# A selective-scan kernel: B times delta x formed by TensorE from bf16 limbs instead of by VectorE from a broadcast

## The chip, the core and the metric

One NeuronCore of a Trainium2 chip runs the whole program. The metric is the device time of one execution in microseconds. The kernel before took 8270.7 us (median of 3 runs, 8266.28 to 8271.67).

## The reference

The program computes three state-space layers, then a GRU layer, then a mixture of eight experts, on 64 sequences of 750 steps with 64 channels. Only the first part matters here. Between layers, neighbouring steps are averaged, so the three layers have 750, 375 and 187 steps.

```python
def _ssm_layer(x, A_log, Dp, W_dbc, W_dt, b_dt):
    A = -jnp.exp(A_log)                                       # 64 channels x 64 states
    dbc = jnp.einsum('ble,ce->blc', x, W_dbc)
    delta, Bm, Cm = jnp.split(dbc, [DT_RANK, DT_RANK + N_STATE], axis=-1)
    delta = jax.nn.softplus(jnp.einsum('blr,er->ble', delta, W_dt) + b_dt)
    dA = jnp.exp(delta[..., None] * A)
    dBx = (delta * x)[..., None] * Bm[:, :, None, :]
    ...
    _, hs = jax.lax.associative_scan(combine, (dA, dBx), axis=1)   # h = dA * h_before + dBx
    y = jnp.einsum('blen,bln->ble', hs, Cm)
    return y + Dp * x
```

For each sequence and step, h is a matrix of 64 channels (e) by 64 states (n). The decay dA is exp(delta times A), and the addend dBx is the product of B (over n) and delta times x (over e).

## The kernel before

The 64 sequences are 32 pairs. The two sequences of a pair lie on the two halves of the 128 partitions, and the partition in a half is the state n. A chunk is 5 steps (T) of all 32 pairs, 160 columns, and the layers have 150, 75 and 38 chunks: 263 in all. The code calls one pass of the pipeline a period. In period p:

- GpSimd and VectorE do chunk p in ten slots, two for each step (half of the channels each). GpSimd multiplies the decay that already lies in `hb` by the state of the step before (line 266). VectorE multiplies the broadcast delta x in PSUM `psX` by B (line 298), then adds it to `hb` (line 303).
- TensorE and ScalarE make the decay of chunk p+1 in 24 steps (`GROUPS`). `delta_broadcast` (line 472) multiplies limbs of delta by limbs of A into `psD`; ScalarE takes the exponential into `hb` (line 402). `psD` has two buffers. A number in 32 bits is split into three bf16 limbs, and nine products of limbs stand for one product, so nine rows are contracted.
- `dx_broadcast` (line 419) copies delta x over the partitions into `psX` with a selecting matrix; `psX` has two buffers, one for each parity of the slot. It stands in TensorE's order at the steps `DX_STEPS`, before the delta matmuls of that step, and waits for the add of two slots earlier.
- `y_matmul` (line 485) contracts h of chunk p-1 with C into `psC`, at eight of the 24 steps; ScalarE evacuates it into `ysb` (line 410).
- For chunk p+2, TensorE projects x into `psS` (lines 456, 457; line 447 makes C of chunk p), ScalarE and VectorE form delta, delta x and the limbs `d3` (lines 368 to 386 and 322 to 331), and SyncE copies the limbs with nine DMAs into `row` (`rows_out`, line 192). TensorE reads `row` in the period after.
- SyncE also stores `ysb` in two halves of five DMAs (`store_y`, line 203).

Each engine has its own instruction list. GpSimd's first multiply of a chunk waits until all 24 exponentials of the chunk are there (line 261). In the layers 1 and 2, y of the layer before is read back, transposed (line 463) and averaged on VectorE at the end of the period (lines 309 and 315). The periods stand in a loop whose body is three periods, with some unrolled periods around each change of layer (`plan`, line 102). The GRU and the experts follow in `tail`.

## Time and profile before

| | |
|---|---|
| median of 3 runs | 8270.7 us |
| profiled execution | 8271.07 us |
| its span | 8269.1 us |
| TensorE busy (matmuls) | 7016.7 us, 85% |
| VectorE busy | 7342.6 us, 89% |
| ScalarE busy | 4738.7 us, 57% |
| GpSimd busy | 6187.3 us, 75% |
| mean granted TensorE clock | 0.57 of 2.4 GHz |

The busy shares are of the whole span. The state-space part goes from the start to about 7240 us, the rest is the GRU and the experts. Busy time of TensorE counts a matmul from its start to a modelled end, so matmuls that lie beside each other on different parts of the array are counted once, and the time a matmul needs to drain is counted too.

### The profile page before, as it was taken

What the parts mean: (1) busy time and instruction counts of PE and PEld (TensorE: products, weight loads), DVE (VectorE), ACT (ScalarE), POOL (GpSimd) and SP (SyncE); (2) the same over time, 40 slices, a digit from 0 to 9 for tenths busy, and PEclk for the clock granted to TensorE, in tenths of its full rate; (3) what the DMA queues carried; (4) which work ended last, traced back from release to release, by engine and by line L of the source; (5) the groups of instructions that cost most, each with busy time, mean ns of one, the idle gap of its engine ahead of it and who ended that gap; (6) DMA issues with size and microseconds to landing.
All of it is one profiled execution on the core that took longest, in us unless ns stands there. A gap on an engine that the chain in (4) does not pass through costs nothing. (4 is left out here: it accounts for less than half of the span.)

```text
span 8269.1 us, 154433 instructions
## 1 busy us (share of the span) xinstructions
PE 7016.7 (85%) x43998; PEld 2912.8 (35%) x43998; DVE 7342.6 (89%) x7888; ACT 4738.7 (57%) x10919; POOL 6187.3 (75%) x2676
## 2 busy tenths in 40 slices
PE   6888888888888888888888888888888888859979
PEld 2333333333333333333333333333333333236645
DVE  6999999999999999999999999999999999943358
ACT  5666666666666666666666666666666666523322
POOL 6888888888888888888888888888888888800000
PEclk9655555555555555555555555555555555565569
DMA  1101100100111011001111111111111111120000
GB/s 28 25 23 25 25 24 24 25 25 23 25 25 25 23 25 25 24 24 25 32 35 35 36 36 34 35 35 36 36 35 36 35 36 36 26 35 0 0 0 15
DMA packets 579385, 221.95 MB, mean 27 GB/s; under 512 B 361722, under 2 KB 579037, under 8 KB 579294
## 3 DMA queue, kind: packets, MB, share of 16 engines
q1 hardware_dynamic: 579294, 220.82, 10.7%
q8 instruction: 47, 0.77, 0.0%
q14 instruction: 44, 0.36, 0.0%
HBM read 56.87 MB, written 33.95 MB: 11 GB/s over the span
## 5 line engine op out<-in xcount | busy, mean ns | idle before, releaser
L266 POOL TENSOR_TENSOR h<-h 128x1024 f32<-128x1024 f32 x2624 | 6126.6, 2348 | 1031.8 <-DVE h L303 890.3
L402 ACT ACTIVATE h<-psD 128x480 f32<-128x480 f32 (+1 forms) x6312 | 3529.8, 589 | 2189.9 <-PE psD L482 2166.6
L303 DVE TENSOR_TENSOR h<-h,psX 128x1024 f32<-128x1024 f32 x2630 | 3211.2, 1221 | 298.6 <-POOL h L266 211.8
L482 PE MATMUL psD<-row,al 32*128 32x160 bf16 x16832 | 2835.1, 317 | 462.2 <-ACT h L402 429.3
L298 DVE TENSOR_TENSOR psX<-psX,bt 128x1024 f32<-128x1024 f32 x2630 | 3220.7, 1225 | 4.1 <-PE psX L425 4.1
L494 PE MATMUL psC<-h,cz 128*32 128x320 f32 x16832 | 2629.6, 717 | 5.2 <-DVE h L303 3.0
L482 PEld LDWEIGHTS psD<-row,al 32*128 32x128 bf16 x16832 | 1382.2, 116 | 2041.9 <-ACT h L402 1636.4
L425 PE MATMUL psX<-row,sel 32*128 32x512 bf16 x5260 | 1528.2, 577 | 543.9 <-DVE h L303 508.0
L425 PEld LDWEIGHTS psX<-row,sel 32*128 32x128 bf16 x5260 | 268.5, 98 | 2092.6 <-DVE h L303 1349.6
L494 PEld LDWEIGHTS psC<-h,cz 128*32 128x32 f32 x16832 | 414.7, 137 | 512.7 <-issue 359.5
L699 POOL TENSOR_TENSOR hT<-hx,hT 128x352 f32 (+1 forms) x17 | 15.7, 924 | 670.0 <-ACT hx L918 670.0
L410 ACT ACTIVATE ysb<-psC 128x320 f32<-128x320 f32 x1052 | 450.1, 428 | 29.2 <-PE psC L494 29.2
L769 DVE SCALAR_TENSOR_TENSOR nt<-rt,bank 64x64 f32<-64x64 f32 x187 | 39.8, 213 | 333.7 <-PE bank L1022 333.7
L456 PE MATMUL psS<-xin,wbd 128*128 128x160 f32 x526 | 237.2, 555 | 35.6 <-DMA xin<-xT_in 35.6
L368 ACT ACTIVATE zt<-psS,bd,wdt 128x160 f32<-128x160 f32 x263 | 127.5, 485 | 243.5 <-PE psS L457 243.5
L447 PE MATMUL psS<-xin,wbd 128*128 128x160 f32 x526 | 225.8, 531 | 17.2 <-DVE xprev L309 14.1
L706 POOL TENSOR_TENSOR hcp<-hT,xnT 128x512 f32 (+1 forms) x12 | 15.2, 1270 | 274.9 <-PE bank L1058 261.8
L349 ACT ACTIVATE xin<-xin 128x160 f32<-128x160 f32 x113 | 38.1, 337 | 302.1 <-DVE xin L315 302.1
L315 DVE TENSOR_TENSOR xin<-xprev 128x160 f32<-128x160 f32 x113 | 185.1, 1638 | 13.5
L361 ACT ACTIVATE cz<-psS 64x160 f32<-64x160 f32 x526 | 170.8, 325 | 42.2 <-PE psS L447 35.8
L457 PE MATMUL psS<-xin,wbd 128*128 128x160 f32 x526 | 194.8, 474 | 0.0
L904 ACT ACTIVATE rt<-bank 64x64 f32<-64x64 f32 x187 | 40.7, 218 | 261.5 <-PE bank L1021 261.5
(122 smaller groups left out, 4009.4 us busy)
## 6 DMA issues: line engine op xcount, KB each, us to landing
row<-d SPq DMA_DIRECT2D x789, 80.0 KB
row<-d SPq DMA_DIRECT2D x1578, 40.0 KB
y<-ysb SPq DMA_DIRECT2D x2630, 8.0 KB, 1.7
yld<-y SPq DMA_DIRECT2D x112, 160.0 KB, 2.4
xin<-xT_in SPq DMA_DIRECT2D x150, 80.0 KB, 1.8
xprev<-xT_in SPq DMA_DIRECT2D x75, 160.0 KB, 2.6
x<-xin SPq DMA_DIRECT2D x113, 80.0 KB, 2.2
xprev<-x SPq DMA_DIRECT2D x37, 160.0 KB, 2.5
```

The costliest lines, as they stand in the source:

```text
L266: nc.gpsimd.tensor_tensor(now, now, before, ALU.mult).then_inc(S["s_u"], 1)
L298: nc.vector.tensor_tensor(psX[:, s % 2], psX[:, s % 2], b_t, ALU.mult).then_inc(S["s_m"], 1)
L303: nc.vector.tensor_tensor(now, now, psX[:, s % 2].rearrange("p e n -> p n e"), ALU.add).then_inc(S["s_h"], 1)
L315: nc.vector.tensor_tensor(xin[k][:].rearrange("p (t n) -> p t n", t=T), pairs[:, 0:2 * T:2, :], pairs[:, 1:2 * T:2, :], ALU.add).then_inc( ...
L402: nc.scalar.activation(hb[ke][:, :, :, e0:e0 + ne].rearrange("p t n e -> p (t n) e"), psD[i % 2][:, 0:ne * COLS].rearrange("p (e c) -> p c ...
L410: nc.scalar.activation(ysb[:, g, :], psC[:, 0:T * HALF], ACT.Copy).then_inc(S["s_ev"], 1)
L425: last = nc.tensor.matmul(psX[:, s % 2, 16 * v:16 * v + 16, :], sel[r, :], row[k][r, :, 1, t * PAIRS:(t + 1) * PAIRS], start=True, stop=True)
L447: nc.tensor.matmul(psS[:, cone], wbd[:, 3 * ls[1] + 2, :], xin[k][:], start=True, stop=True).then_inc(S["s_cp"], 1)
L456: nc.tensor.matmul(psS[:, zone], wbd[:, 3 * l2, :], xin[kx][:], start=True, stop=True)
L457: nc.tensor.matmul(psS[:, bone], wbd[:, 3 * l2 + 1, :], xin[kx][:], start=True, stop=True).then_inc(S["s_zb"], 1)
L482: last = nc.tensor.matmul(psD[i % 2][:, v * COLS:(v + 1) * COLS], al[r, l, j + v, :], row[k][r, j + v, 0, :], start=True, stop=True)
L494: last = nc.tensor.matmul(psC[32 * j:32 * j + 32, 0:T * HALF], czv[:, 4 * g + j, 32 * h:32 * h + 32], hb[k][:, :, 8 * g + 2 * j + h, :], s ...
```

## The change

VectorE's multiply goes. TensorE forms the product itself: for each pair of sequences and each step, one matmul contracts nine rows, with the limbs of B as weights (64 states) and the limbs of delta x as the moving operand (64 channels). The add on VectorE then reads finished products from `psX`. GpSimd's multiplies keep their number and size; the code that would give VectorE a share of them is there, with `DV = 0`, so it does nothing.

- `products` replaces `dx_broadcast`: 32 matmuls of 64 columns a slot in place of 2 of 512. The four of each j lie on four different row groups of the array, and on two halves of its columns.
- B and delta x need their pairs on other partitions than `d3` has them. So three parts (delta, delta x, B) are split into limbs (`d3` has 480 columns in each limb, not 320), `limbs_out` sends delta to `row` as before (nine DMAs) and the other two to DRAM (`ub`, two DMAs), and `limbs_in` reads nine rows of them back into `um` one period later (nine DMAs). An element of `um` that a matmul reads is 160 bytes from the next.
- The delta matmuls write 64 partitions each, so there are two where there was one, one for each half; they keep 160 columns.
- `bt`, `yq` and their ScalarE copies go. The averaging between layers has one operand in PSUM and one in SBUF in each of its three operations. The limbs of A for one layer stand in `al`, which is loaded again before each of the layers 1 and 2 (18 DMAs each).
- `store_y` is one call of five DMAs for all of `ysb`; ScalarE's first evacuation of a chunk waits for the stores of the chunk before. `row` and `um` have two buffers, and the loop's body is six periods.

```diff
@@ plan, run
-                n = (b - a + 1) // 3
+                n = (b - a + 1) // 6
...
-                        for j in range(3):
-                            period(i * 3 + (a + j), (a + j) % 3, layers(a + j), a + j)
+                        for j in range(6):
+                            period(i * 6 + (a + j), (a + j) % 3, layers(a + j), a + j)
@@ SyncE
-            def rows_out(c, c0):
...
+            def limbs_out(c, c0):
+
+                k = c0 % 2
                 sp.wait_ge(S["s_p2"], c + 1)
                 for r in LIMB9:
...
+                    sp.dma_start(row[k][r:128:16, :, :], d3[:, :, 0, r // 3, :]).then_inc(s_row[k], 16)
+                for a in range(2):
+                    sp.dma_start(ub[k, :, a].rearrange("q n x -> n q x"), d3[:, a, 1:3, :, :].rearrange("p q l x -> p (q l) x")).then_inc(S["s_us"], 16)
+
+            def limbs_in(c, c0):
+
+                k, there, free = c0 % 2, snap(sp, c * 32 + 32), snap(sp, c * SLOTS - SLOTS)
+                sp.wait_ge(S["s_us"], there)
+                wait(sp, S["s_dxb"], free, (c0 - 1) * SLOTS)
+                for r in LIMB9:
+                    j, i = r // 3, r % 3
+                    sp.dma_start(um[k][r:128:32, :, :, :], ub[k, j:4 + i:3 + i - j].rearrange("q a (b n) x -> (a b) q (n x)", b=2)).then_inc(s_um[k], 16)
@@ SyncE, period
+                if p0 + 1 in FIRST[1:]:
+                    sp.wait_ge(S["s_exp"], (p0 + 1) * STEPS)
+                    limbs_of_A(layer_of(p0 + 1))
                 if 2 <= p0:
-                    store_y(p - 2, p0 - 2, 1, layer_of(p0 - 2))
+                    store_y(p - 2, p0 - 2, layer_of(p0 - 2))
...
+                if ls[2] is not None:
+                    limbs_in(p + 1, p0 + 1)
...
-                    rows_out(c, c0)
-                if ls[0] is not None:
-                    store_y(p - 1, p0 - 1, 0, ls[0])
+                    limbs_out(c, c0)
@@ VectorE
+                        now = columns(hb[k])[:, :, t, es]
                         dve.wait_ge(S["s_dxb"], n)
-                        if s == 0:
-                            dve.wait_ge(S["s_bt"], p + 1)
-                        b_t = bt[k][:, t * PAIRS:(t + 1) * PAIRS].unsqueeze(1).broadcast_to([128, 32, PAIRS])
-                        nc.vector.tensor_tensor(psX[:, s % 2], psX[:, s % 2], b_t, ALU.mult).then_inc(S["s_m"], 1)
-
-                        now = hb[k][:, t, :, es]
-                        dve.wait_ge(S["s_m"], n)
...
                         dve.wait_ge(S["s_u"], n)
-                        nc.vector.tensor_tensor(now, now, psX[:, s % 2].rearrange("p e n -> p n e"), ALU.add).then_inc(S["s_h"], 1)
+                        nc.vector.tensor_tensor(now, now, psX[:, s % 2], ALU.add).then_inc(S["s_h"], 1)
@@ ScalarE
-                if g % 2 == 0:
-                    wait(act, s_y[g // 2], c * 80, c0)
+                if g == 0:
+                    wait(act, S["s_y"], c * 80, c0)
@@ TensorE
-            def dx_broadcast(c, c0, k, s):
-                t = s // 2
+            def products(c, c0, s):
+
+                k, t, hf = c0 % 2, s // 2, s % 2
+                if s == 0:
+                    pe.wait_ge(s_um[k], halves(c, c0) * ROWS)
                 wait(pe, S["s_h"], c * SLOTS + (s - 1), c0 * SLOTS + s - 1)
-                for v in (0, 1):
-                    q = 2 * (s % 2) + v
-                    r = slice(32 * q, 32 * q + 32)
-                    last = nc.tensor.matmul(psX[:, s % 2, 16 * v:16 * v + 16, :], sel[r, :], row[k][r, :, 1, t * PAIRS:(t + 1) * PAIRS],
-                                            start=True, stop=True)
+                for j in range(8):
+                    tp = t * 16 + hf * 8 + j
+                    for r in range(4):
+                        a, b, rows = r // 2, r % 2, slice(32 * r, 32 * r + 9)
+                        last = nc.tensor.matmul(psX[64 * b:64 * b + 64, hf, a, HALF * j:HALF * j + HALF], um[k][rows, 1, :, tp], um[k][rows, 0, :, tp],
+                                                start=True, stop=True)
                 last.then_inc(S["s_dxb"], 1)
@@ TensorE, delta_broadcast
-                r = slice(32 * q, 32 * q + 32)
                 for v in range(ne):
-                    last = nc.tensor.matmul(psD[i % 2][:, v * COLS:(v + 1) * COLS], al[r, l, j + v, :], row[k][r, j + v, 0, :], start=True, stop=True)
+                    for b in range(2):
+                        r = slice(64 * b + 32 * (q // 2), 64 * b + 32 * (q // 2) + 16 * (q % 2) + 9)
+                        last = nc.tensor.matmul(psD[i % 2][64 * b:64 * b + 64, v * COLS:(v + 1) * COLS], al[q % 2][r, j + v, :], row[k][r, j + v, :],
+                                                start=True, stop=True)
                 last.then_inc(S["s_db"], 1)
```

TensorE's list around the first steps of a period in layer 0, in the kernel before. L425 is the broadcast of delta x, L482 the delta matmuls, L447, L456 and L457 the projections, L494 y.

```order
L425 MATMUL psX<-row,sel 128x512 [waits s_h]
L425 MATMUL psX<-row,sel 128x512
L482 MATMUL psD<-row,al 128x160 [waits s_exp,s_row2]
L482 MATMUL psD<-row,al 128x160 x2
L447 MATMUL psS<-xin,wbd 128x160 [waits s_p2]
L482 MATMUL psD<-row,al 128x160 [waits s_exp]
L482 MATMUL psD<-row,al 128x160 x2
L494 MATMUL psC<-h,cz 32x320 [waits s_cz,s_h]
L494 MATMUL psC<-h,cz 32x320 x3
```

The same place in the changed kernel, where L466 is `products`, L522 the delta matmuls, L487 the projection for C and L535 y.

```order
L466 MATMUL psX<-um 64x64 [waits s_h]
L466 MATMUL psX<-um 64x64 x31
L514 ISA
L518 ISA [waits s_row1]
L522 MATMUL psD<-row,al 64x160 [waits s_exp]
L522 MATMUL psD<-row,al 64x160 x5
L134 REGISTER_ALU
L487 MATMUL psS<-xin,wbd 128x160 [waits s_p2]
L522 MATMUL psD<-row,al 64x160 [waits s_exp]
L522 MATMUL psD<-row,al 64x160 x5
```

The 2 broadcasts became 32 products at the same place, and 3 delta matmuls became 6; the order of the groups is the same.

SyncE's list over one period of layer 1 in the kernel before: the limbs of one chunk go out (L199, L201), then both halves of y (L209), then y and x of the layer before come in.

```order
L190 DMA x<-xin 128x160 [waits s_xin]
L199 DMA row<-d 8x16x320 [waits s_p2]
L201 DMA row<-d 8x16x160 x2
L199 DMA row<-d 8x16x320
L201 DMA row<-d 8x16x160 x2
L199 DMA row<-d 8x16x320
L201 DMA row<-d 8x16x160 x2
L209 DMA y<-ysb 16x2x64 [waits s_ev]
L209 DMA y<-ysb 16x2x64 x4
L209 DMA y<-ysb 16x2x64 [waits s_ev]
L209 DMA y<-ysb 16x2x64 x4
L181 DMA yld<-y 80x4x128 [waits s_y1,s_y0,s_xs]
```

The same in the changed kernel (L212 and L214 are `limbs_out`, L223 is `limbs_in`, L231 the store of y).

```order
L201 DMA x<-xin 128x160 [waits s_xin]
L212 DMA row<-d 8x32x80 [waits s_p2]
L212 DMA row<-d 8x32x80 x8
L214 DMA ub<-d 128x6x80 x2
L231 DMA y<-ysb 16x4x64 [waits s_ev]
L231 DMA y<-ysb 16x4x64 x4
L223 DMA um<-ub 4x2x5120 [waits s_dxb,s_us]
L223 DMA um<-ub 4x2x5120 x8
L193 DMA yld<-y 80x1x128 [waits s_y,s_xs]
```

Between the limbs going out and y of the layer before coming in, SyncE issues 25 DMAs in place of 19, and the store of y stands behind two more of them.

## Rows read from the trace of the kernel before

**Rows 1.** Busy time by stretch; columns: stretch, length, engines (instructions), clock, DMA.
```profile
200.00:4000.00 3800.00, 3284.39 (x21869) 1258.55 (x21867) 3549.62 (x3408) 2348.07 (x5254) 3301.43 (x1421) 0.55 0.10 25
4250.00:6050.00 1800.00, 1534.54 (x10153) 602.64 (x10152) 1748.52 (x1672) 1109.41 (x2574) 1510.97 (x645) 0.54 0.14 35
8062.00:8150.00 88.00, 88.00 (x437) 50.85 (x437) 73.78 (x114) 26.15 (x38) 5.08 (x4) 1.00 0.05 15
```

**Rows 2.** Groups by line; columns: work, count, busy us, mean ns, idle before.
```profile
L266 POOL TENSOR_TENSOR h<-h 128x1024 f32<-128x1024 f32 x2624 | 6126.6, 2348 | 1031.8 <-DVE h L303 890.3 <-ACT h L402 97.7
L298 DVE TENSOR_TENSOR psX<-psX,bt 128x1024 f32<-128x1024 f32 x2630 | 3220.7, 1225 | 4.1 <-PE psX L425 4.1
L303 DVE TENSOR_TENSOR h<-h,psX 128x1024 f32<-128x1024 f32 x2630 | 3211.2, 1221 | 298.6 <-POOL h L266 211.8 <-POOL h L263 1.3 <-DVE psX L298 0.3
L315 DVE TENSOR_TENSOR xin<-xprev 128x160 f32<-128x160 f32 x113 | 185.1, 1638 | 13.5
L322 DVE TENSOR_TENSOR psS<-psS,rz 128x160 f32<-128x160 f32 x263 | 85.7, 326 | 39.0 <-ACT psS L377 39.0
```

**Rows 3.** The adds of line 303: durations, first and last start.
```profile
L303 DVE TENSOR_TENSOR h<-h,psX x2630: 1220/1221/1223, 66.6 to 7235.4; 128x1024 f32<-128x1024 f32 x188
```

**Rows 4.** Timeline, end of one period and start of the next; start, duration, work.
```profile
3005.39 1.22 DVE L303 TENSOR_TENSOR h<-h,psX 128x1024 f32<-128x1024 f32 x1
...
3006.67 0.61 PE L425 MATMUL psX<-row,sel 32*128 32x512 bf16 x2
...
3008.55 0.45 ACT L402 ACTIVATE h<-psD 128x320 f32<-128x320 f32 x1 [0.19 <-PE psD L482]
...
3009.17 4.63 POOL L266 TENSOR_TENSOR h<-h 128x1024 f32<-128x1024 f32 x2 [2.53 <-DVE h L303]
```

**Rows 5.** Timeline, four multiplies of GpSimd without a wait.
```profile
3013.75 9.30 POOL L266 TENSOR_TENSOR h<-h 128x1024 f32<-128x1024 f32 x4
```

**Rows 6.** Timeline of TensorE inside a period.
```profile
3013.47 0.90 PE L456 MATMUL psS<-xin,wbd 128*128 128x160 f32 x2
...
3014.84 0.58 PE L482 MATMUL psD<-row,al 32*128 32x160 bf16 x3
3015.35 1.29 PE L494 MATMUL psC<-h,cz 128*32 128x320 f32 x8
3016.58 0.61 PE L425 MATMUL psX<-row,sel 32*128 32x512 bf16 x2
...
3019.78 0.60 PE L425 MATMUL psX<-row,sel 32*128 32x512 bf16 x2
3019.78 1.00 PE L482 MATMUL psD<-row,al 32*128 32x160 bf16 x6
3020.71 1.29 PE L494 MATMUL psC<-h,cz 128*32 128x320 f32 x8
```

**Rows 7.** Timeline: the last limb, the DMAs that follow, the next delta matmul.
```profile
3028.13 0.48 DVE L331 TENSOR_TENSOR d<-psS,d 128x320 bf16<-128x320 f32 x1
...
3028.64 0.66 SPq L199 DMA_DIRECT2D row<-d  x1
...
3033.20 1.23 SPq L201 DMA_DIRECT2D row<-d  x2
...
3034.73 3.71 SPq L209 DMA_DIRECT2D y<-ysb  x5
...
3036.01 0.37 PE L482 MATMUL psD<-row,al 32*128 32x160 bf16 x3
```

**Rows 8.** Instruction queue (packets, MB, share): whole span, then 300 to 4000 us.
```profile
q8 instruction: 47, 0.77, 0.0%
...
q8 instruction: 2, 0.03, 0.0%
```

**Rows 9.** The router's matmuls and the loads of A's limbs: durations, first and last start.
```profile
L1036 PE MATMUL bank<-rw,xnT x96: 374/374/394, 7998.6 to 8018.9; 128*128 128x16 f32 x96
...
L157 SPq DMA_DIRECT2D al<-as x54: 522/537/706, 23.0 to 110.5; - x54
```

More of the change, by code:

```diff
@@ L108, in plan @@
                     b -= 1
-                n = (b - a + 1) // 3
+                n = (b - a + 1) // 6
                 out.append(("loop", a, n))
                 nxt = FIRST[l + 1] + 2 if l < 2 else TOTAL + 2
-                out += [("one", p) for p in range(a + 3 * n, nxt)]
+                out += [("one", p) for p in range(a + 6 * n, nxt)]
             return out
@@ L140, in thirds, with halves, x_stores, columns @@
         def thirds(c, c0):
-            return turn[0] + (c0 // 3 + 1)
+            return turn[0] * 2 + (c0 // 3 + 1)
+        def halves(c, c0):
+            return turn[0] * 3 + (c0 // 2 + 1)
+        def x_stores(n, n0):
+            return n * 16 if n0 <= CHUNKS[1] else n * 32 - CHUNKS[1] * 16
+        def columns(v):
+            return v.rearrange("p a t x e -> p a t (x e)")
         @block.sync
         def _(sp):
-            sp.dma_start(at[:], Alog.rearrange("e l n -> e (l n)")).then_inc(S["s_const"], 16)
+            sp.dma_start(at[:], Alog.rearrange("r l n -> r (l n)")).then_inc(S["s_const"], 16)
             sp.dma_start(wbd[:], Wbd).then_inc(S["s_const"], 16)
@@ L169, in load_y @@
                 chunks = min(2, CHUNKS[l - 1] - 2 * n0)
-                at_row, at_x = snap(sp, n * (2 * COLS)), snap(sp, n * 2)
+                at_x = [snap(sp, n * 2 + v) for v in range(chunks)]
+                at_t = [snap(sp, (n * 2 + v) * T) for v in range(chunks)]
                 stored = snap(sp, (n * 2 + (FIRST[l - 1] + chunks)) * 80)
@@ L196, in rows_out @@
+            def limbs_out(c, c0):
+                k = c0 % 2
                 sp.wait_ge(S["s_p2"], c + 1)
                 for r in LIMB9:
-                    if r % 3 == 0:
-                        sp.dma_start(row[k][r:128:16, :, :, :], d3[:, r // 3, :]).then_inc(s_row[k], 16)
-                    else:
-                        sp.dma_start(row[k][r:128:16, :, 0, :], d3[:, r // 3, zone]).then_inc(s_row[k], 16)
-            def store_y(c, c0, half, l):
-                at_t, there = [snap(sp, (c - FIRST[l]) * T + t) for t in range(T)], snap(sp, c * YG + (2 * half + 2))
+                    sp.dma_start(row[k][r:128:16, :, :], d3[:, :, 0, r // 3, :]).then_inc(s_row[k], 16)
+                for a in range(2):
+                    sp.dma_start(ub[k, :, a].rearrange("q n x -> n q x"), d3[:, a, 1:3, :, :].rearrange("p q l x -> p (q l) x")).then_inc(S["s_us"], 16)
@@ new lines, in limbs_in, with store_y @@
+            def limbs_in(c, c0):
[5 more added lines that the diff above has]
+                    sp.dma_start(um[k][r:128:32, :, :, :], ub[k, j:4 + i:3 + i - j].rearrange("q a (b n) x -> (a b) q (n x)", b=2)).then_inc(s_um[k], 16)
+            def store_y(c, c0, l):
+                at_t, there = [snap(sp, (c - FIRST[l]) * T + t) for t in range(T)], snap(sp, c * YG + YG)
@@ L284, in _, with limb, three_by_half, decay @@
             nc.vector.tensor_copy(as3[:, :, 2, :], atv).then_inc(S["s_as"], 1)
+            def limb(j):
+                return d3[:, :, :, j, :].rearrange("p a q x -> p q a x")
+            def three_by_half():
+                return psS[:, three].rearrange("p (q a x) -> p q a x", q=3, a=2)
+            def decay(p, p0, k, s):
+                t, es = s // 2, slice(512 * (s % 2) + 512 - HALF * DV, 512 * (s % 2) + 512)
+                now = columns(hb[k])[:, :, t, es]
+                before = columns(hb[(k + 2) % 3])[:, :, T - 1, es] if t == 0 else columns(hb[k])[:, :, t - 1, es]
+                if s == 0:
+                    dve.wait_ge(S["s_exp"], p * STEPS + STEPS)
+                if t == 0 and p0 in FIRST:
+                    nc.vector.memset(now, 0.0).then_inc(S["s_v"], 1)
+                else:
+                    wait(dve, S["s_h"], p * SLOTS + (s - 1), p0 * SLOTS + s - 1)
+                    nc.vector.tensor_tensor(now, now, before, ALU.mult).then_inc(S["s_v"], 1)
             def period(p, k, ls, p0):
@@ L648, in _ @@
             load(down[:], io["down"])
-            for b in range(2):
-                for q in range(4):
-                    load(hT[64 * b + 16 * q:64 * b + 16 * q + 16, 0:CHUNKS[2] * COLS].rearrange("p (c n) -> p c n", n=COLS),
-                         io["x2"][:, 32 * q + 16 * b:32 * q + 16 * b + 16, :].rearrange("c p n -> p c n"))
+            load(hT[:, 0:CHUNKS[2] * COLS].rearrange("p (c n) -> p c n", n=COLS), io["x2"].rearrange("c p n -> p c n"))
             sp.wait_ge(S["t_z"], 6)
```

217 lines of the change are left out of this document (107 added, 110 removed).

## The prediction

> **What bounds the kernel now.** I read the busy time by stretch first, then the groups by line, then the timeline of one period, since shares over the whole span mix three stages. In the stretch of layer 0, VectorE is busy 3549.6 of 3800 us, GpSimd 3301.4, TensorE 3284.4, ScalarE 2348.1 [rows 1]. GpSimd runs 1421 instructions there, ten a period, so a period is 3800 / 142.1 = 26.74 us; in layer 1 it is 1800 / 64.5 = 27.91 us [rows 1]. The adds run from 66.6 to 7235.4 us [rows 3]; 262 periods of 27.4 us lie between, and some 1100 us outside them aren't touched. In a period VectorE does ten times 1.225 + 1.221 = 24.5 us [rows 2], plus its small operations. It is the bound while the slots run.
>
> It is not the bound at the change of periods. There the reader is to see a chain: the add of the ninth slot ends at 3005.39 + 1.22 = 3006.61, 0.06 us later TensorE broadcasts delta x, then come the last three steps of delta matmuls and exponentials, the last one ending at 3009.00, and at 3009.17 GpSimd starts the next chunk [rows 4]. From the end of that add to GpSimd's start it is 2.56 us. The wait is for the exponentials (line 261), although the row's label names VectorE.
>
> **VectorE after the change.** The multiply goes: 12.25 us a period. The adds stay. Small operations grow from 320 to 480 columns: 160 columns take 0.326 [rows 2], 320 take 0.48 [rows 7], so 480 about 0.65, twice: +0.3 us. VectorE falls to about 15 us and is out.
>
> **GpSimd, the next bound.** Its operation has the same size. Four in a row take 9.30 us, the last lasting 2.35 [rows 5, 2], so one starts each 2.32 us; two in a row give 2.29 [rows 4]. I take 2.30. From its first start to the end of the ninth add it is 8 x 2.30 + 2.34 + 0.06 + 1.22 = 22.0 us. Then the chain of 2.56 us follows. In it the broadcast lay beside the delta matmuls (0.60 and 1.00 us both start at 3019.78 [rows 6]), since they used other row groups. The products use all four, so their time is added: 0.5 us (below). Period from this side: 22.0 + 2.56 + 0.5 = 25.05 us. That is the floor.
>
> **TensorE.** Prices at the lower clock level, from starts in [rows 6]. A group of y: 16.58 - 15.35 = 1.23 us, eight of them 9.8. A delta matmul: six lie between 3019.78 and 3020.71 with one change to y's tiling, three between 3014.84 and 3015.35 with one; the difference is 0.42 / 3 = 0.14, and I use 160 columns at 0.134 us, change 0.11 us. The projections: 13.47 to 14.84 for two of them, half of it for the third, 2.1 us. The delta pairs write two halves of the array and I cost them as one. Up to the last product wait there are 58 delta matmuls (7.8 us) and 8 changes (0.9): 9.8 + 7.8 + 0.9 + 2.1 = 20.6 us, and nine slots of products.
>
> A slot of products is 8 rounds of 4 matmuls. This operation does not stand in the trace. Low bound: four tiles run together as y's do (its 8 matmuls of 320 columns take 1.29 us [rows 6]; one after another, 8 x 320 x 0.84 ns would be 2.15 us at the least), loads hide, so 8 x 64 columns x 0.84 ns = 0.43 us. High bound, far off: the router's matmuls have 16 columns and a full load of 128 32-bit weights each, 20.3 us / 96 = 0.21 us [rows 9]; eight such rounds are 1.7 us. The nearest row is the delta matmul, where a load hides behind a matmul; with a little between rounds I take 0.50 us. Nine of them: 4.5, in sum 25.1 us.
>
> The first delta matmul of a period waits for `row`. Today 3036.01 - 3028.61 = 7.40 us lie between the end of the last limb and it, with nine DMAs of about 0.64 us between [rows 7]. In the changed kernel the last limb ends at 6 x 2.30 + 2.34 + 1.28 + 0.65 = 18.1 us, so the delta matmul comes at 25.5, 0.5 us behind GpSimd's next start.
>
> So TensorE needs 0.5 + 25.1 + 0.5 + 2.56 = 28.7 us at the lower level: more than today's period. The rows show a granted clock of 0.55 at 86% busy, so a tenth of the time at 2.4 GHz, 0.54 in layer 1, and 1.00 in the stretch of the experts where TensorE never idles [rows 1]. With the gaps nearly filled I take 0.15 of the time at the upper level in layer 0 and 0.12 in the others; that is a choice between these rows. Layer 0: 0.5 + 25.1 / 1.15 + 3.06 = 25.4 us, 1.34 less than today. In layers 1 and 2 the transposes add 0.7 us: 0.5 + 25.8 / 1.12 + 3.1 = 26.6 us, 1.3 less. VectorE's operation of 1.64 us [rows 2] there is gone too; it hid nothing else that bounds afterwards.
>
> **Two fixed costs.** The limbs of A are loaded anew before layers 1 and 2, in a place where TensorE waits for them: 18 x 0.54 [rows 9] + about 2, about 12 us, and SyncE's other issues stand behind them; I take 14 each, 28 in all (bounds 10 and 50). The loop: today 3700 us of looping bring in 2 packets of TensorE's instructions, 47 in the whole span [rows 8], so a body of three periods is fetched once. The new body has six periods, each with about three times the instructions, so it may have to be fetched again each time round. Bounds 0 and 3 us for each of some 40 turns; I take 1 us: 40. The Trainium skill ("Runtime: NRT & Kernel Launch", Instruction fetch mechanics) says that TensorE holds 2048 instructions and that a taken branch out of what is held forces a fetch first. By it the stall comes at every turn, and the packets of today's loop agree with a body that fits.
>
> **Sum.** Against the profiled execution of 8271 us (the median is the same, 8270.7): 150 x 1.34 = 201, 112 x 1.3 = 147, less 28 and 40: 280 us. Forecast 7990 us, own range 7850 to 8200.
>
> **Rivals.**
>
> *TensorE isn't felt.* If the products cost 0.43 or the clock answers more strongly, the floor of 25.05 holds in all layers: 150 x 1.69 + 112 x 2.86 = 574, less 68: 7765 us. For it: the experts' clock. Against it: 86% busy moved the clock only to 0.55, and the added work is narrow (nine rows).
>
> *The products cost much more, and TensorE is the bound: slower.* The period of layer 0 is 0.5 + (20.6 + 9 s) / 1.15 + 2.56 + s with s for a slot; it reaches 26.74 at s = 0.65 us, 20 ns for each load and matmul. If loads and matmuls take turns in a tile instead of overlapping, s is 0.85 to 0.95. At s = 0.80: 28.0 and about 29.3 us a period, +1.3 and +1.4: +195 +160 +68, 8695 us. At 0.95: 9060. For it: every operand is read at a step of 160 bytes, weights too, and no row shows such a read; 32 semaphore-free pairs follow each wait in a burst. Against it: y's time [rows 6] says that loads and matmuls of different tiles run together. A page has a price for this: "TensorE: Matmul & The Clock Gate" (Wait — 56ns, not 53.3ns?) of the Trainium skill says that starts never come closer than about 25 ns, which would be 0.8 us a slot, an estimate. No row shows a long stream of matmuls as short as these, so it stays open. The Trainium skill ("SBUF — State Buffer", Door 1: The DMA port swizzle) also says that each access to another 16-byte line pays a penalty, which every element here would; no run shows how much.
>
> *SyncE is late: slower or no gain.* It has 26 to 31 issues a period in place of 20 to 22. After the last limb (18.1) come nine at 0.64, two into DRAM, five of y at 0.74 (3.71 / 5 [rows 7]): about 29.2, 4.1 into the next period, landing near 6. ScalarE's first evacuation wants the stores at about 5.5. If each of the two DMAs into DRAM needs 1.5 us rather than 0.65, exponentials stand 2 us behind the evacuation, and the matmuls behind them. Costing 2 us a period, it is 262 x 2 on top of the forecast: 8515 us. `um` is less tight: it has until 22 us into the period.
>
> *The change doesn't do what it says* can be left out, since the order lists show the products in place of the broadcasts and VectorE's list without the multiply.
>
> **Chances.** Forecast 0.36; TensorE not felt 0.21; products dear 0.29 up to 9100 and 0.06 beyond; SyncE late 0.08. What a measurement of this kernel can tell from no change is about 0.2%, 17 us. Faster: 0.35 + 0.21 + 0.01 of the last = 0.57; same 0.03; slower 0.40. The range takes in both bounds that I hold possible and leaves out the far one: 7680 to 9100.
>
> **What would show it.** VectorE at about 15 us a period, GpSimd starting each 2.30 us in the slots and waiting about 3 us once a period. The products of a slot within 0.5 us from first to last start. A granted clock of 0.57 to 0.6 in the state-space part. If the products last 0.8 us or more, or GpSimd waits inside the slots for adds that wait for TensorE, the slow rival holds. Instruction packets in the thousands instead of 47 would show the loop's body fetched at every turn. The forecast is wrong if TensorE's clock stays at 0.55 with no gaps left, or if the first delta matmul comes more than 1 us behind GpSimd's start.

## The result, and the profile of the changed kernel

The changed kernel takes 10480.2 us (median of 4 runs, 10479.85 to 10481.47), the kernel before, measured beside it, 8271.19 us (8266.28 to 8272.33): the ratio is 1.2672, 95% interval 1.2651 to 1.2694. It is slower by 27%. The forecast was 7990 us, the range 7680 to 9100.

From the page of the changed kernel (line, engine, operation; count; busy us, mean ns; idle time before and what ended it):

```profile
span 10478.2 us, 342091 instructions
...
PE 9800.1 (94%) x139730; PEld 6278.6 (60%) x139730; DVE 4365.5 (42%) x5371; ACT 4806.1 (46%) x10430; POOL 6211.5 (59%) x2675
...
PEclk9999999999999999999999999999999999996559
...
q1 hardware_dynamic: 1377244, 447.05, 20.5%
q8 instruction: 1179, 19.32, 0.8%
...
L288 POOL TENSOR_TENSOR h<-h 128x1024 f32<-128x1024 f32 x2624 | 6164.9, 2370 | 3216.5 <-ACT h L439 1982.4
...
L342 DVE TENSOR_TENSOR h<-h,psX 128x1024 f32<-128x1024 f32 x2630 | 3211.6, 1221 | 4601.1 <-PE psX L466 2962.5
L466 PEld LDWEIGHTS psX<-um 9*64 9x64 bf16 x84160 | 3822.4, 262 | 1549.1 <-DVE h L342 952.9
L466 PE MATMUL psX<-um 9*64 9x64 bf16 x84160 | 4251.2, 345 | 169.4 <-issue 119.9
L522 PE MATMUL psD<-row,al 9*64 9x160 bf16 (+1 forms) x33664 | 4113.3, 333 | 314.1 <-ACT h L439 255.8
...
L535 PE MATMUL psC<-h,cz 128*32 128x320 f32 x16832 | 2722.2, 741 | 4.2 <-ACT ysb L447 3.4
```

VectorE's multiply, line 298 of [rows 2], is gone, and VectorE is busy 4365.5 us. GpSimd's operation still costs what it did. TensorE is the bound at 94%. The adds, 298.6 us of waiting before in [rows 2], now wait 4601.1 us, 2962.5 of it for the products of line 466.

The same stretches as in [rows 1] (the second one begins later, since layer 1 does); columns as there:

```profile
200.00:4000.00 3800.00, 3593.58 (x55338) 2303.09 (x55337) 1517.13 (x1495) 1813.26 (x3845) 2505.64 (x1068) 1.00 0.22 45
5600.00:7200.00 1600.00, 1529.36 (x23041) 982.62 (x23039) 672.00 (x753) 762.17 (x1634) 1043.28 (x444) 1.00 0.25 53
```

GpSimd runs 1068 instructions in the 3800 us, where it ran 1421. A period of layer 0 is 35.0 us in place of 26.8, of layers 1 and 2 35.7 in place of 28.0 (medians of the starts of GpSimd's first multiply).

Each period's chain stands in the timeline, one slot and the next (start, duration, work, idle before):

```profile
3009.49 1.22 DVE L342 TENSOR_TENSOR h<-h,psX 128x1024 f32<-128x1024 f32 x1 [3.30 <-PE psX L466]
...
3010.79 2.38 POOL L288 TENSOR_TENSOR h<-h 128x1024 f32<-128x1024 f32 x1 [2.15 <-DVE h L342]
...
3010.99 1.22 PE L466 MATMUL psX<-um 9*64 9x64 bf16 x23
...
3012.59 1.22 DVE L342 TENSOR_TENSOR h<-h,psX 128x1024 f32<-128x1024 f32 x1 [0.85 <-PE psX L466]
```

The multiply of 3010.79 could start only when the add of 3009.49 had ended. The add of 3012.59 had its own multiply done since 3008.64 and began 0.05 us after its last product: inside the slots GpSimd waits for VectorE, VectorE for TensorE. The first product of that slot starts at 3010.99, the add that it serves 1.60 us later. In layer 0 this is so in the slots 3 to 9 of a period; in the slots 0 to 2 the add still follows its multiply (medians of 0.05 and 0.10 us). Durations and first and last start:

```profile
L342 DVE TENSOR_TENSOR h<-h,psX x2630: 1210/1221/1224, 56.9 to 9457.9; 128x1024 f32<-128x1024 f32 x188
...
L535 PE MATMUL psC<-h,cz x16832: 432/741/743, 82.6 to 9470.0; 128*32 128x320 f32 x199
```

The whole loss lies between the first and the last add: 9401 us in place of 7169 [rows 3]. The second row is one to keep for the clock. A y matmul of the same shape lasts 432 ns at the least and 741 as a rule. In the kernel before, the 1194 of them that lie inside records of TensorE's upper level (2.4 GHz) last some 432 to 457 ns, the 14811 inside records of the lower (1.2 GHz) some 741. There 8.3% of them were under 600 ns, here 0.1%.

### The profile page after: what moved, and what is told of

Same layout as the page of the kernel before. It is cut to its first block and busy times, and to the rows that moved or that the text cites. A ratio compares the mean times of both kernels' runs of the same rounds, so it can differ in the third digit from the quotient of the medians.

```text
span 10478.2 us, 342091 instructions
## 1 busy us (share of the span) xinstructions
PE 9800.1 (94%) x139730; PEld 6278.6 (60%) x139730; DVE 4365.5 (42%) x5371; ACT 4806.1 (46%) x10430; POOL 6211.5 (59%) x2675
## 5 line engine op out<-in xcount | busy, mean ns | idle before, releaser
L288 POOL TENSOR_TENSOR h<-h 128x1024 f32<-128x1024 f32 x2624 | 6164.9, 2370 | 3216.5 <-ACT h L439 1982.4
L342 DVE TENSOR_TENSOR h<-h,psX 128x1024 f32<-128x1024 f32 x2630 | 3211.6, 1221 | 4601.1 <-PE psX L466 2962.5
L466 PEld LDWEIGHTS psX<-um 9*64 9x64 bf16 x84160 | 3822.4, 262 | 1549.1 <-DVE h L342 952.9
L466 PE MATMUL psX<-um 9*64 9x64 bf16 x84160 | 4251.2, 345 | 169.4 <-issue 119.9
L522 PE MATMUL psD<-row,al 9*64 9x160 bf16 (+1 forms) x33664 | 4113.3, 333 | 314.1 <-ACT h L439 255.8
L522 PEld LDWEIGHTS psD<-row,al 9*64 9x64 bf16 (+1 forms) x33664 | 2535.1, 145 | 1527.3 <-ACT h L439 1406.7
L535 PE MATMUL psC<-h,cz 128*32 128x320 f32 x16832 | 2722.2, 741 | 4.2 <-ACT ysb L447 3.4
L535 PEld LDWEIGHTS psC<-h,cz 128*32 128x32 f32 x16832 | 423.2, 140 | 479.5 <-issue 470.4
L447 ACT ACTIVATE ysb<-psC 128x320 f32<-128x320 f32 x1052 | 448.3, 426 | 30.9 <-PE psC L535 26.5
L352 DVE SCALAR_TENSOR_TENSOR psS<-xprev,dsk,psS 128x160 f32<-128x160 f32 x113 | 44.0, 389 | 475.1 <-PE psS L503 475.1
L487 PE MATMUL psS<-xin,wbd 128*128 128x160 f32 x526 | 237.1, 555 | 0.0
L366 DVE TENSOR_TENSOR psS<-psS,rz 128x160 f32<-128x160 f32 x263 | 87.5, 333 | 311.6 <-ACT psS L422 311.6
L371 DVE TENSOR_TENSOR psS<-psS,d 128x480 f32<-128x480 f32 x263 | 175.3, 667 | 95.8 <-ACT d L429 95.8
L374 DVE TENSOR_TENSOR d<-psS,d 128x480 bf16<-128x480 f32 x263 | 172.9, 657 | 93.9 <-ACT d L432 93.9
L497 PE MATMUL psS<-xin,wbd 128*128 128x160 f32 x526 | 194.8, 474 | 0.0
L496 PEld LDWEIGHTS psS<-xin,wbd 128*128 128x128 f32 x526 | 131.6, 310 | 80.2 <-issue 80.2
```

The source lines that it names most:

```text
L288: nc.gpsimd.tensor_tensor(now, now, before, ALU.mult).then_inc(S["s_u"], 1)
L342: nc.vector.tensor_tensor(now, now, psX[:, s % 2], ALU.add).then_inc(S["s_h"], 1)
L371: nc.vector.tensor_tensor(three_by_half(), three_by_half(), limb(0), ALU.subtract).then_inc(S["s_r1"], 1)
L374: nc.vector.tensor_tensor(limb(2), three_by_half(), limb(1), ALU.subtract).then_inc(S["s_p2"], 1)
L447: nc.scalar.activation(ysb[:, g, :], psC[:, 0:T * HALF], ACT.Copy).then_inc(S["s_ev"], 1)
L466: last = nc.tensor.matmul(psX[64 * b:64 * b + 64, hf, a, HALF * j:HALF * j + HALF], um[k][rows, 1, :, tp], um[k][rows, 0, :, tp], start=Tr ...
```

## Experiments

Theory: a product's operands, read at steps of 160 bytes, take three times as long as contiguous ones, and the rest of the loss is the upper clock level that did not come. Rivals: the many short matmuls themselves; the refetched loop body; the one operand alone. In the text a round is four products, one in each row group; a slot has eight rounds. Its time is the distance of the rounds' starts within a slot.

### Contiguous operands: e1_contig, e2_weights_contig, e3_moving_contig

```
-  um[k][rows, 1, :, tp], um[k][rows, 0, :, tp]
+  um[k][rows, 1] as one row, columns 64 * tp to 64 * tp + 63, and um[k][rows, 0] likewise
```

e1 has both operands so, e2 only the first (weights), e3 only the second (moving). The values are then others; counts and places stay. The starts are those of the product matmuls.

> The changed kernel, but each product matmul reads 64 neighbouring elements of um for its weights and 64 for its moving operand, instead of elements 160 bytes apart. The same DMAs, matmuls and waits; the numbers multiplied are not the right ones. In the changed kernel a round of four products (four tiles) starts each 160 ns, a slot takes 1.29 us and a period 35.0 us. Theory A (the step of 160 bytes makes TensorE read one column in 3 cycles of 1.2 GHz): a round falls to 53 to 60 ns, a slot to about 0.45 us, the period by 10 x 0.83 to about 26.8 us, the time to about 8300 us. Theory B (in one tile a load and a matmul take turns): a round stays at 107 ns or more, a slot at 0.85 us, the time at 9300 or more. Theory C (TensorE starts an instruction only each 20 ns, eight a round): nothing changes, 10480 us.

> The changed kernel with neighbouring elements for the weights only; the moving operand keeps its step of 160 bytes. The numbers multiplied are not the right ones. Theory A, if loads alone are slow: like both neighbouring, about 8300 us. Theory A, if the moving operand is slow as well and each hides behind the other: the round stays at 160 ns, 10480 us. Theory B: a round of 107 to 213 ns. Theory C: 10480 us.

> The changed kernel with neighbouring elements for the moving operand only; the weights keep their step of 160 bytes. The numbers multiplied are not the right ones. Theory A with slow loads (a load shows 230 ns here against 123 ns for the delta matmuls' loads of the same 64 columns): 160 ns a round still, 10480 us. If only the moving operand were slow: about 8300 us. Theory C: 10480 us.

e1: 8749.16 us, ratio to before 1.0578 (1.056 to 1.0596). e2: 9752.94 us, e3: 10365.47 us, one run each. A round starts each 160 ns in the changed kernel, 53 in e1, 127 in e2, 160 in e3; a slot's 32 starts span 1.30, 0.54, 1.04 and 1.25 us on average (1.21, 0.40, 0.89 and 1.15 in the median slot; delta matmuls stand among the products of others). So the step costs 107 ns a round, and 10480 - 8749 = 1731 us in all. Either operand alone at 160 bytes costs most of it: strided weights alone (e3) cost all of it in a round, a strided moving operand alone (e2) 74 ns. That fits a load and a matmul that overlap, where the slower one sets the pace. e2's 127 ns alone would also fit its theory B; what speaks against that is e1's 53. In its time e1 missed: theory A had 8300 us, with a period of 26.8 us in place of 28.6. From e1's page, its first and last add, and the stretch of layer 0:

```profile
L466 PEld LDWEIGHTS psX<-um 9*64 9x64 bf16 x84160 | 1696.0, 142 | 1645.6 <-DVE h L342 1092.8
L466 PE MATMUL psX<-um 9*64 9x64 bf16 x84160 | 2046.8, 241 | 264.4 <-DVE h L342 143.0
...
L342 DVE TENSOR_TENSOR h<-h,psX x2630: 1210/1221/1224, 55.8 to 7727.8; 128x1024 f32<-128x1024 f32 x188
...
200.00:4000.00 3800.00, 3451.88 (x67746) 1804.65 (x67744) 1832.39 (x1832) 2169.56 (x4705) 3034.85 (x1307) 1.00 0.27 55
```

A load is 142 ns in place of 262, a matmul 241 in place of 345. The kernel is still 5.8% slower than before: the step is the larger part of the loss, not all of it.

### Fewer matmuls: e4_four_wide

```
-  for j in range(8): four products of 64 columns, weights at tp + j
+  four products of 512 contiguous columns, weights at tp
```

> The changed kernel with four matmuls of 512 neighbouring columns a slot, one for each tile, in place of 32 of 64; the weights keep their step. The same number of columns passes through each tile, with an eighth of the loads and instructions; the products are not the right ones. All three theories: a slot of about 0.45 to 0.6 us. The period then tells what is left without the price of the products: my sum said 28.7 us with TensorE at 1.2 GHz all the time, 25.4 with 15 in 100 of the time at 2.4 GHz, and 25.05 where GpSimd bounds. The body of the loop has 2600 instructions of TensorE for six periods instead of 6460: if instructions are fetched again at each turn because the body does not fit, the one long period in six (38.6 against 35.0 us) should stay, perhaps shorter.

8857.53 us, one run, 1.2% above e1 though it has an eighth of the products (its four loads a slot keep the step of 160 bytes). At equal columns, the count of matmuls is not what costs. The rival of the short matmuls falls.

### From which step it costs: e_step2, e_step4, e_step8

e1 with both operands at steps of 2, 4 and 8 elements (4, 8 and 16 bytes).

> The contiguous form of the changed kernel (e1_contig, round 53 ns, 8749 us) with both operands of a product read at steps of 4 bytes (2 elements); other values, same counts. Theory A (any step above 2 bytes costs what 16 bytes cost: 128 ns a round, 9757 us): 9757 us within 1%. Theory B (the price goes with the step up to 16 bytes or starts beyond some width): round 53 to 110 ns, 8749 to 9500 us.

> As e_step2 with steps of 8 bytes (4 elements). Theory A (any step above 2 bytes costs the same as 16 bytes): round 128 ns, 9757 us within 1%. Theory B (the price goes with the step): between e_step2 and e_step8.

> The contiguous form of the changed kernel (e1_contig: a round of four products each 53 ns, 8749 us) with both operands of a product read at steps of 16 bytes (8 elements) in place of 2; other values, same counts and places. [...] Theory B (each step that is not 2 bytes costs like 160 bytes): round 160 ns, period 35 us, about 10,480 us. Between (some cost for each step): 9200 to 9800 us.

8747.95, 8839.94 and 9756.91 us, one run each. With 2 bytes (e1) and 160 (the changed kernel) the series is:

| step, bytes | round, ns | period of layer 0, us | time, us |
|---|---|---|---|
| 2 | 53 | 28.64 | 8749 |
| 4 | 53 | 28.64 | 8748 |
| 8 | 61 | 28.99 | 8840 |
| 16 | 120 | 32.39 | 9757 |
| 160 | 160 | 34.99 | 10480 |

The groups of line 466 with 8 bytes, then with 16:

```profile
L466 PEld LDWEIGHTS psX<-um 9*64 9x64 bf16 x84160 | 1814.8, 146 | 1644.0 <-DVE h L342 1098.3
```

```profile
L466 PEld LDWEIGHTS psX<-um 9*64 9x64 bf16 x84160 | 3006.8, 207 | 1582.7 <-DVE h L342 1109.8
```

So 16 bytes already cost 67 ns of the 107, and 4 bytes nothing. No run shows from which step on the other 40 ns fall due. The Trainium skill ("SBUF — State Buffer", Door 1: The DMA port swizzle) says two things of this, that steps of up to 8 bf16 elements are free, and that a 16-byte line wants two accesses or more for full speed. For TensorE the runs go against the first (8 elements, 120 ns) and nearly with the second: four accesses a line are free, two cost 8 ns, one costs 67. That 160 bytes cost more than 16, with one access a line in both, neither of the two explains.

### What brings the upper clock level: e5_rows32, e6_products32, a7_rows32, b5_rows128

```
-  rows = slice(32 * r, 32 * r + 9)                            # products
+  rows = slice(32 * r, 32 * r + 32)                           # e5, e6, a7
-  r = slice(64 * b + 32 * (q // 2), ... + 16 * (q % 2) + 9)   # delta matmuls
+  r = slice(64 * b + 32 * (q // 2), ... + 32)                 # e5, a7
```

The added rows are zero. e5 and e6 are built on e1, a7 on the changed kernel. b5 is the kernel before with b2's edit (below) and, in the delta matmuls, `r = slice(0, 128)`.

> The contiguous form of the changed kernel (e1_contig, 8749 us) with 32 rows in every product and every delta matmul in place of 9 and 25, the added rows zero; the same counts, columns and places. Theory A (with matmuls of few rows TensorE's upper clock level does not come, and the y matmuls of 128 rows alone had brought it for 8% of them in the kernel before): the share of y matmuls below 600 ns rises from 0.1% to 5% or more, and the time falls below 8749 us by 1 to 3%. Theory B (the count of rows does nothing to it; it is that the stretches of y matmuls are shorter or otherwise filled): share stays below 1%, 8749 us within 0.3%, period 28.6 us.

> e5_rows32 (8107 us, 54% of the y matmuls below 600 ns) with the 32 rows in the products alone; the delta matmuls have 9 and 25 rows again, as in e1_contig (8749 us, 0.1%). Theory A (the rows of all matmuls add up, and the products, 12.8 of 34 us of TensorE's work at 160 bytes and some 5.3 at 2 bytes, carry part of it): share between 5 and 40%, time between 8200 and 8650 us. Theory B (only the delta matmuls' rows count, which fill the longest stretches): share under 2% and 8749 us within 0.5%.

> The changed kernel with 32 rows in every product and delta matmul in place of 9 and 25, the added rows zero, so that the output stays the same; the operands of the products at steps of 160 bytes as in the changed kernel. Theory A (the count of rows decides on TensorE's upper clock level also here): the share of y matmuls below 600 ns rises from 0.1% to over 10%, and the time falls below 10,480 us, down to 10,480 - 0.3 x (y 9.8 + delta 8.6 of 35 us) or some 9500 us. Theory B (at steps of 160 bytes the array is fed a third as densely, so the upper level stays away): 10,480 us within 1%, share under 2%.

> b2_psum_average (8156 us) with all 128 rows in each delta matmul in place of 32; the sums then are over all four groups of rows and so not delta's, their count, columns and places unchanged. Theory A (the upper clock level comes the more often, the more rows the matmuls between the y matmuls have): the share of y matmuls below 600 ns rises from 9% to over 30%, and the time falls by 1 to 4% to 7830 to 8080 us, as far as TensorE is on the path. Theory B (in this kernel the engine's idle time, not its rows, keeps the level down): share under 15% and 8156 us within 0.5%.

| kernel | rows in product, delta | y matmuls under 600 ns | time, us |
|---|---|---|---|
| e1_contig | 9, 9 or 25 | 0.1% | 8749 |
| e6_products32 | 32, 9 or 25 | 12.4% | 8527 |
| e5_rows32 | 32, 32 | 53.7% | 8107 |
| changed kernel | 9, 9 or 25 | 0.1% | 10480 |
| a7_rows32 | 32, 32 | 0.0% | 10495 |
| b2 | -, 32 | 8.9% | 8156 |
| b5_rows128 | -, 128 | 53.8% | 8273 |

The clock's row and the y matmuls, of e5:

```profile
PEclk9767777767776777777777777777777777765569
...
L537 PE MATMUL psC<-h,cz 128*32 128x320 f32 x16832 | 2107.1, 582 | 5.6 <-DVE h L344 2.8
```

and of e6:

```profile
PEclk7555555555555555555555555555555555565569
...
L537 PE MATMUL psC<-h,cz 128*32 128x320 f32 x16832 | 2581.2, 705 | 4.4 <-DVE h L344 2.8
```

With the counts, the columns and the places the same, zero rows alone take 642 us from e1 to e5, 7.3% where theory A had 1 to 3. The median period of layer 0 is 25.14 us there, next to the floor of 25.05 that the prediction had for it. Busy time doesn't order these kernels: in the stretch of layer 0 TensorE is busy 3594 of 3800 us in the changed kernel and 3452 in e1, at the lower level, 3284 in the kernel before [rows 1] with 8% of the y matmuls at the upper one, and 3133 in e5 with half of them.

```profile
200.00:4000.00 3800.00, 3132.88 (x75539) 1661.49 (x75537) 2041.17 (x2051) 2401.81 (x5252) 3387.55 (x1459) 0.74 0.30 61
```

The Trainium skill ("TensorE: Matmul & The Clock Gate", Part 1: The HAM clock gate) makes the level a matter of how busy the engine has been; the profile's busy time, which I took for that, is not it here. Nor do rows alone do it: with operands at 160 bytes a7 has the rows and stays at the lower level, 10495 us, as its theory B had it. The column of the granted clock must be read with care: it says 1.00 for e1 and for the changed kernel, whose y matmuls last 741 ns, the lower level's duration, and 0.74 for e5, whose y matmuls are at 582 on average. The trace of e1 holds its first record of the clock at 7738 us, that of the changed kernel at 9468, that of e5 at 121, and where none lies yet the column reads 1.00. Inside the records the durations agree with it. Durations of a matmul of constant shape tell the level, the column alone doesn't.

b5 was a miss in time. The level came, and the kernel got 117 us slower than b2 (one run; L485 is the delta matmuls, L428 the broadcast, L497 y):

```profile
L485 PE MATMUL psD<-row,al 128*128 128x160 bf16 x16832 | 2512.6, 281 | 249.3 <-ACT h L405 233.5
L428 PE MATMUL psX<-row,sel 32*128 32x512 bf16 x5260 | 1320.4, 498 | 1044.2 <-DVE h L303 1038.7
...
L497 PE MATMUL psC<-h,cz 128*32 128x320 f32 x16832 | 2103.4, 582 | 4.7 <-DVE h L303 3.0
```

The next period's first broadcast came 0.45 us after the ninth add in place of 0.06, and GpSimd's start 3.07 in place of 2.56 us after it. In the kernel before, broadcast and delta matmuls share a start [rows 6]. That matmuls of all 128 rows leave no place for a broadcast beside them, and that this is the cause, is argued; no run isolates it.

### A layout for real data: a9_blocked_rows32

```
-  um [128, 2, 64, 80]            ub [2, 6, 2, 128, 80]       # states, columns
+  um [128, 2, 10, 64, 8]         ub [2, 2, 2, 6, 10, 64, 8]  # groups of 8 columns outside the states
```

> The changed kernel with 32 rows as in a7_rows32, and the limbs of B and delta x laid out in DRAM and in SBUF by groups of 8 columns with the states outside them, so that the operands of a product are read at steps of 16 bytes in place of 160; the store to DRAM is in pieces of 16 bytes in place of 160 (four DMAs a chunk in place of two). Output as the changed kernel's. Theory A (the step and the rows are what the change lost its gain by): as the contiguous form with 32 rows, 8107 us, between 8050 and 8200, ratio to before 0.98; it is faster than before. Theory B (the pieces of 16 bytes come too late for the products, some 7680 of them a chunk through 16 engines): over 8750 us, with products waiting for um's loads.

13924.95 us, ratio 1.6847 (1.6818 to 1.6875): the time is in theory B's range, far up, but the wait is another than it named. From the page and the waits of ScalarE and TensorE (L539 is y, L451 its evacuation):

```profile
q1 hardware_dynamic: 5020320, 447.09, 81.0%
```

```profile
ACT ysb L451 <- DMA y<-ysb: 3653.8, 258, 21.5
PE psC L539 <- ACT ysb L451: 3603.7, 260, 21.3
```

The bytes are the same as in the changed kernel, the packets 5.02 million in place of 1.38, and the DMA engines are busy 81% of the time. The store goes out in 128 x 2 x 6 x 10 = 15360 pieces of 16 bytes a chunk, twice what the expectation counted. The products hardly wait for `um` (18 us in the whole span). It is the store of y that lands late: ScalarE's evacuations wait for it, and TensorE for them, some 14 us a period and up to 21.3. A slot of products took 1.05 us on average, as in e_step8 (1.03), and the upper level stayed away (0.3% of the y matmuls). So by e_step8's time, 9757 us, the layout would hardly have paid even with free DMAs; that is argued, no run has it. A round costs nothing extra only at steps of 4 bytes or less.

### The loop's body: b1_body12

```
-  with eng.Fori(0, n) as i: 3 periods, n = (b - a + 1) // 3
+  with eng.Fori(0, n) as i: 12 periods, n = (b - a + 1) // 12
```

> The kernel before, with the body of its hardware loop lengthened: one turn now makes 12 periods in place of 3, so that it holds some 4190 TensorE instructions in place of some 1050; nothing else differs. Theory A (the 3.6 us that every sixth period of the changed kernel took longer are the fetching of the loop body's instructions from DRAM at each turn, since the body of 6460 TensorE instructions no longer stays on the engine, while one of 1050 does): this kernel, whose products are on no TensorE, shows periods of about 3 us more at each turn, q8's instruction packets rise well above 47, and the time is before plus (turns x 3 us) less what fewer turns save, some +10 to +40 us: 8280 to 8310 us. Theory B (the long period is something of the products at the turn, such as their queue of loads drained and filled again): no long period here, packets stay few, time 8240 to 8271 us.

8312.03 us, ratio 1.0049 (1.0032 to 1.0066): the kernel before, only with a longer body, is 41 us slower. Its instruction packets, and TensorE's wait for nothing that the profile shows (total, times, longest):

```profile
q8 instruction: 407, 6.67, 0.4%
```

```profile
PE psX L425 <- issue: 61.3, 16, 5.2
```

Packets were 47 [rows 8]. Every twelfth period lasts about 2.4 us longer than its neighbours. The same stands in the changed kernel once in each turn of six periods, 38.6 in place of 35.0 us in layer 0, 37 times in all (36 of them in this row):

```profile
PE psX L466 <- issue: 119.9, 36, 3.8
```

That is theory A. The Trainium skill ("Runtime: NRT & Kernel Launch", Instruction fetch mechanics) names 2048 instructions held by TensorE. Bodies of about 1050 loads and matmuls were fetched once, of about 3110 (e4, not the 2600 of its expectation), 4190 and 6470 at each turn, which agrees.

### A version that beats both: b2_psum_average, b4_dx_last, b6_by_layer

b2 takes one part out of the change alone, where the averages of neighbouring steps are formed:

```
-  xprev = dsk * xprev + psS          # 320 columns, then pairs of xprev added
+  psS odd steps = dsk * xprev + psS  # 160 columns, in PSUM
+  xprev even steps = dsk * xprev + psS
+  xin = xprev even + psS odd
```

> The kernel before with one part of the change alone: the averages of neighbouring steps are formed from one operand in PSUM and one in SBUF, as the change has them, in place of both in SBUF. Theory A (VectorE's adds on the boundary's path are priced as in the changed kernel's trace, and the boundary chain shortens by what the average loses, about 1.1 us in each of 112 periods): about 8150 us, ratio 0.985. Theory B (something else ends last at the boundary, so the shorter op is refilled): 8271 us within 0.2%.

> b2 with the broadcast of delta x for the next chunk's first slot taken out of step 21 and put behind the last delta matmul of step 23, so that the exps of steps 21 to 23 no longer stand behind a wait for the ninth add of the boundary. Theory A (in the kernel before this wait holds TensorE's queue, and with it the exps and GpSimd, for 0.7 to 1.1 us a period): 112 x 0.7 to 1.1 = 80 to 120 us below b2, some 8030 to 8070 us. Theory B (GpSimd has enough exps ahead of it at that point): equal to b2 within 0.3%; a third, the first slot's update now comes later and it is slower than b2 by up to 1 us a period.

> b4_dx_last for the periods in which the next chunk of inputs is of layer 0, and b2_psum_average for the rest. By the periods of those two (layer 0: 26.62 against 26.76 us; layers 1 and 2: 27.12 against 26.99): 150 x 0.14 us below b2 = 8135 us, 8125 to 8145. Rival: the gain of the later broadcast in layer 0 is given back at the turn of the layers, equal to b4 (8146 us).

b2: 8155.94 us, ratio 0.9862 (0.9846 to 0.9879). The three operations that replace lines 309 and 315:

```profile
L311 DVE SCALAR_TENSOR_TENSOR psS<-xprev,dsk,psS 128x160 f32<-128x160 f32 x113 | 43.9, 388 | 35.8 <-PE psS L466 35.8
L313 DVE SCALAR_TENSOR_TENSOR xprev<-xprev,dsk,psS 128x160 f32<-128x160 f32 x113 | 42.3, 374 | 0.0
...
L318 DVE TENSOR_TENSOR xin<-xprev,psS 128x160 f32<-128x160 f32 x113 | 36.4, 322 | 13.2
```

The add of 1638 ns with both operands in SBUF [rows 2] is one of 322 ns with one of them in PSUM. Layers 1 and 2 go from 28.04 to 26.93 us a period, layer 0 stays at 26.80, and 112 x 1.1 = 123 us against 115 measured. Shapes and steps of the two adds are the same; what differs is that the old one reads SBUF twice. In the kernel before it lasts from 325 ns up, and where it is long, GpSimd is multiplying (start, duration):

```profile
L315 DVE TENSOR_TENSOR xin<-xprev x113: 325/1635/1826, 4026.8 to 7158.8; 128x160 f32<-128x160 f32 x113
```

```profile
6011.97 4.71 POOL L266 TENSOR_TENSOR h<-h 128x1024 f32<-128x1024 f32 x2 [2.21 <-ACT h L402]
...
6012.71 1.78 DVE L315 TENSOR_TENSOR xin<-xprev 128x160 f32<-128x160 f32 x1
```

The add ends at 6014.49, and the first of GpSimd's two multiplies at about 6011.97 + 2.35 = 6014.32, so the add ends 0.18 us after it. It is the same in 111 of the 113 adds: each began beside a running multiply and ended 0.18 us after that one did. The other two, of 325 ns, began beside a memset of GpSimd, which reads nothing, and did not wait for its end. The Trainium skill ("SBUF — State Buffer", Who interferes with whom) has this as a port that GpSimd and VectorE's second SBUF input share, which the rows and b2 agree with. It is the part of the change that was good.

b4: 8145.52 us, ratio 0.9847 (0.9831 to 0.9864), a miss: 10 us, not 80 to 120. From the ninth add to GpSimd's start it is 2.42 us in place of 2.56. The broadcast's wait for the add holds 0.14 us of that chain, not the 0.7 to 1.1 that I had read out of [rows 4]; layers 1 and 2 get slower by 0.2. b6 takes each where it is better: 8125.93 us (8121.46 to 8131.29), ratio to before 0.9826 (0.981 to 0.9843). It computes what the kernel before does and beats both kernels, before by 1.7% and the changed one by 22%.

## Why the prediction was wrong

**The sum, with what the runs showed in its place.** The kernel with contiguous operands splits the miss of 2490 us: 1731 us are the step, and 759 lie between the forecast and e1. Of these the upper level that didn't come is 150 x (28.64 - 25.4) + 112 x (28.97 - 26.6) = 751, if e1's periods are what the sum gives at the lower level. The loop's body comes on top, 37 turns x 2.6 in e1 less the 40 taken: 56. The sum is 48 us over, about 10 of which is the reload of A below.

**The term that failed first: a slot of products at 0.50 us.** It was bounded by 0.43 and 1.7, and the value between was taken from rows of contiguous operands. Measured: 0.54 contiguous (0.43 where rounds follow each other steadily), so the step of reasoning about loads that hide was right, and 1.30 with the change's operands. The step of 160 bytes stood in the slow rival as what spoke for it, and its worst case, 1.7 us, stood in the bounds; but the range ended at a slot of 0.95. With no row for the read, the bound should have been kept in the range.

**The second: 15% and 12% of the time at the upper level.** They were drawn between 8% at 86% busy and the experts' stretch, as if busy time decided. At 95% busy (3593.58 of 3800 us) it was 0.1%. The alternative written on the way, all of it at the lower level, gave 28.7 us; e1 measured 28.64. The total of TensorE's work, priced from starts in [rows 6], was thrown off by a guess laid over it. That the two agree so closely is in part luck, for the parts don't: the sum let the next chunk's first products start right after the ninth add and GpSimd 3.06 us after it. In e1 they come 2.95 us and GpSimd's start 5.76 us after it (3.41 and 7.03 in the changed kernel), while the slots up to that add take 22.9 us, not 25.6. TensorE is behind by then; the sum had it waiting. Of kernels with equal counts and columns, the one with more rows had more of the upper level (e1, e6, e5).

**The slow rival** ("the products cost much more") is what happened. Its formula with a slot of 1.29 us and no upper level gives 0.5 + 20.6 + 9 x 1.29 + 2.56 + 1.29 = 36.6 us where 35.0 was measured, so some of the chain lay beside. Its reason from the 25 ns between starts is not seen: the four products of a round start within 12 ns of each other, and 32 of them take 0.43 us in e1's steady rounds, 13 ns each.

**The fixed costs.** The body was refetched at each turn, about 3.5 us long each time, where 1 was taken and 3 was the bound: 37 x 3.5 = 130 us in place of 40. Reloading A's limbs made the two periods at the layers' turns 45.0 and 44.5 us, 9.3 and 8.8 over their neighbours of 35.7, where 14 each was taken.

**What held.** VectorE falls out (1517 of 3800 us). GpSimd's operation keeps its price, 2370 ns, and it isn't the bound. The exponentials still end right before GpSimd's start (0.16 us). SyncE was not late: ScalarE's evacuations of y waited 30.9 us in the whole span, 26.5 of them for TensorE, so that rival didn't occur in the changed kernel; a9 shows what it looks like when it does. The conversion of VectorE's gain into TensorE's work was seen, and its direction turned on two numbers.

## What to carry to other kernels

Before work is moved onto a bound engine, measure its operand's read, not only its arithmetic: 64 columns at 16 or more bytes between elements cost two to three times what they cost at 2 to 4. Lay the data out so that the operand's free axis is contiguous, and see in the same sum what the DMA pays for that layout in packets. And read the clock's level from the duration of a matmul of constant shape. An average of busy time did not tell it here, and kernels alike but for their filled rows differed in it.

## What was not expected of the hardware

The granted clock's column can read 1.00 where all durations are those of 1.2 GHz (741 ns against 432 at the upper level); the trace then holds no record of the clock yet, and inside records the two agreed. Rows of zeros made a kernel 7.3% faster (8749 to 8107 us), with the upper level in 54% of its y matmuls in place of 0.1%; why rows do this no run shows. And an operation of VectorE with two operands in SBUF stands behind GpSimd's running multiply (1635 ns in the middle, 325 at the least), which the sum had taken for the operation's own price.
